# Divided down products: seventeen instead of twelve, every down product one slot later, and the activation's parts made at other places

## The chip, the cores and the metric

One core of one Trainium2 chip runs the kernel. Its engines work side by side, each through its own list of instructions in order: TensorE (PE, with its weight loads on the row PEld), VectorE (DVE), ScalarE (ACT), GpSimd (POOL) and SyncE (SP), which here only starts transfers. They wait for each other by semaphores. The metric is the device time of one execution in microseconds (us), as the median of several runs; before the change it is 137.28 us (three runs, 136.94 to 137.58).

## The reference

Eight batches of 256 tokens with 128 features pass one cross attention and one mixture of experts:

```python
x = x + xattn(layernorm(x), ctx)      # q@Wq.T, k@Wk.T, v@Wv.T; the scores are normalised over
                                      # (query, key) of a batch, softmax, attn @ value @ Wo.T
h = layernorm(x)
shared = swiglu(h @ sw1 + sb1) @ sw2 + sb2
probs = softmax(h @ gate_w + gate_b)  # 8 experts, the best 2 are kept
cw = one_hot(top2) * top2_probs
routed = sum over e of cw[e] * (swiglu(h @ rw1[e] + rb1[e]) @ rw2[e] + rb2[e])
x = x + shared + routed               # swiglu(a, b) = silu(a) * b
```

Inputs and outputs are fp32. Every expert is computed for every token, and the weight `cw` is zero where an expert was not chosen.

## The kernel before

**Tiling.** The 2048 tokens are four chunks of 512 (c = 0 to 3). For each chunk the shared expert and eight routed ones are nine experts (e = 0 to 8). One expert of one chunk is a slot, so that slot n = 9c + e runs from 0 to 35. Token columns are the moving side, 512 at a time, and a product fills one bank of 128 x 512.

**A slot.** TensorE computes the two halves of the hidden product (`hidden(c, e, 0)` and `hidden(c, e, 1)`, called here hid0 and hid1). Each is three products in a reduced fp32 form (fp32r), of head and rest parts: x head by w head, x rest by w head, x head by w rest. ScalarE turns hid0 into `silu` (L555). VectorE multiplies it by the expert's weight (`silu<-silu,cw_all`, L822, here called the scale of the slot, none for e = 0) and then forms `act` = (hid1 + bias) * silu (L830). The down product `down(n)` multiplies `act` by `w2` and adds it to bank OUT_B over the nine experts of the chunk. Just ahead of the one with e = 1 stands one product for the biases (`cw_t,b_parts`).

**Two forms of down.** A plain down product reads `act` and `w_sb` in full fp32 (it shows as two rows of PE). A divided one is three fp32r products: `act_head,w_head`, `act_head,w_rest` and `act_rest,w_head`. For it ScalarE rounds `act` to `act_head` (L547, "head") and VectorE subtracts that from `act` to get `act_rest` (L839, "rest"). The list `DIVIDED` says which slots are divided: 9, 12, 13, 18, 21, 22 and 27 to 32. The last two (34 and 35) are computed straight into token order (`straight_down`).

**Order of work.** Nothing is scheduled by a planner; each engine's program is a loop over the slots, and tables (`PE_AT`, `ACT_AT`, `DVE_AT`, `POOL_AT`) say in which slot and at which place of it the pieces of the attention of the next chunks run. In slot n TensorE does hid0(n), hid1(n), then `down(n - 2)`; in the last slot `down(33)` stands between hid0(35) and hid1(35). ScalarE does silu(n), then head(n - 1) if that slot is divided. VectorE does scale(n), rest(n - 1), act(n); where e is 0 or 1 the rest stands ahead of the scale. Where e = 2 ScalarE begins with `out_bias` of the chunk before, which needs that chunk's last down product.

**Waits that matter.** hid1(n) waits for act(n - 2), since two banks are shared in turn. act(n) waits for down(n - 3), since `act` has three buffers. A divided down waits for its rest. The first down product of a chunk waits for out_bias of the chunk before. The routing of a chunk is a chain: x_head and x_rest (L515, L760), router products, logits, exponential, selection, `cw_cols` (L811), transposes on TensorE (L1062), `cw_rows` (L530), a write to DRAM (L342) and the broadcast reads `cw_all` (L349), for which scale(9c + 1) waits.

Of the kernel before, what the change touches and what calls it, by code (L numbers as in the profile page):

```python
# [24 lines left out]
F32 = mybir.dt.float32  # L25
F32R = mybir.dt.float32r
ALU = mybir.AluOpType
# [3 lines left out]
P = 128  # L31
# [4 lines left out]
def xattn_moe_kernel(nc, x, ctx, wq, wk, wv, wo, gate_w, gate_b, sw1, sb1, sw2, sb2, rw1, rb1, rw2, rb2, out):  # L36
# [14 lines left out]
    with ExitStack() as stack:  # L51
# [84 lines left out]
        silu = sb("silu", [P, 3, N])  # L136
        act = sb("act", [P, 3, N])
        act_head, act_rest = sb("act_head", [P, 3, N], F32R), sb("act_rest", [P, 3, N], F32R)
# [160 lines left out]

        DIVIDED = [n for n in range(NX, LAST - STRAIGHT) if n >= NX * (C - 1) or n % NX in (0, 3, 4)]  # L300
        W2_GROUPS = [(0, 5), (5, NX)]
# [146 lines left out]
        def _(scalar):  # L448
# [96 lines left out]
            def act_heads(n):  # L545
                scalar.wait_ge(act_sb, n + 1)
                copy(act_head[:, n % 3, :], act[:, n % 3, :]).then_inc(act_head_sb, 1)  # L547

# [77 lines left out]
            for n in range(NX * C):  # L626
                c, e = n // NX, n % NX
                if e == 2 and c >= 1:
                    out_bias(c - 1)
                for piece, k in due(ACT_AT, n, 0):  # L630
                    pieces[piece](k)
                if n >= 1:
                    expert_silu(c, e)
                if n - 1 in DIVIDED:
                    act_heads(n - 1)
                if n == 2:
                    w1_heads(3)
                for piece, k in due(ACT_AT, n, 1):
                    pieces[piece](k)
                for piece, k in due(ACT_AT, n, 2):  # L640
                    pieces[piece](k)
                if n in (5, 6):
                    w2_heads(n - 5)
# [3 lines left out]
        def _(dve):  # L647
# [165 lines left out]
            def expert_gate(c, e, between):  # L813
# [10 lines left out]
                for h, cols in parts(n):  # L824
                    if e >= 1:
                        dve.wait_ge(scaled_sb, E * c + e + h)
                    dve.wait_ge(b_ps, n + 1)
                    if n >= 3:
                        dve.wait_ge(y_ps, n - 2)
                    dve.scalar_tensor_tensor(act[:, k, cols], hid(n, 1)[:, cols], b1_cols[:, 1, e:e + 1], silu[:, k, cols],  # L830
                                             ALU.add, ALU.mult).then_inc(act_sb, 1)
# [5 lines left out]
            def act_rests(n):  # L837
                dve.wait_ge(act_head_sb, divided(n))
                dve.tensor_tensor(act_rest[:, n % 3, :], act[:, n % 3, :], act_head[:, n % 3, :].bitcast(F32), ALU.subtract).then_inc(act_rest_sb, 1)  # L839

# [82 lines left out]
            for n in range(NX * C):  # L923
# [3 lines left out]
                run(n, 0)  # L927
                if n - 1 in DIVIDED and e <= 1:
                    act_rests(n - 1)

                def between():
                    if n - 1 in DIVIDED and e >= 2:
                        act_rests(n - 1)
                    run(n, 1)
# [10 lines left out]
        def _(pe):  # L945
# [150 lines left out]
            def down(n):  # L1096
# [17 lines left out]
                else:  # L1114
                    pe.wait_ge(act_sb, n + 1)
                    mm(OUT_B[:, :], w2_sb[:, e, :], act[:, k, :], first, final).then_inc(y_ps, 1)

# [19 lines left out]
            def straight_down(n):  # L1137
                for h, cols in out_parts(C - 1):
                    pe.wait_ge(act_sb, n + 1 + (h if n == LAST else 0))
                    for i in range(cols.start // P, cols.stop // P):  # L1140
                        tile = slice(i * P, (i + 1) * P)
                        last = mm(TILE_BANKS[i][:, 0:D], act[:, n % 3, tile], w2_sb[:, n % NX, :], False, n == LAST)
                        if n == LAST:
# [63 lines left out]
            for n in range(NX * C):  # L1207
# [6 lines left out]
                if n == 1:  # L1214
                    transpose_cw(0)
                if n == LAST:
                    down(n - 2)
                hidden(c, e, 1)
# [9 lines left out]
                run(n, 3)  # L1228
                if 2 <= n < LAST:
                    down(n - 2)  # L1230
                if e == 1 and by_product(c, e):
# [32 lines left out]
```

## Time and profile before

| | |
|---|---|
| median of the runs | 137.28 us |
| the profiled execution | 138.01 us |
| its span | 135.9 us |
| TensorE busy | 128.9 us, 95% |
| VectorE busy | 108.5 us, 80% |
| ScalarE busy | 83.1 us, 61% |

The span runs from the first to the last instruction of the engines, and 2.1 us of the profiled execution lie around it. Ends of matmuls are modelled, so rows of PE overlap; what a product costs is read from the start of one row to the start of the next. Behind a plain down product the first row of the next slot is recorded too early (it starts while the second half of the down product still streams), so the true start of that slot is the start of its second product less 0.23 us.

### The profile page before, as it was taken

Reading aid. Unit: us, or ns where it says so; the run is one execution under the profiler, and the core shown is the slowest. Engines: PE = TensorE matmul, PEld = TensorE weight load, DVE = VectorE, ACT = ScalarE, POOL = GpSimd, SP = SyncE. Lnnn points to the kernel's source line nnn. Section 1 sums busy time; section 2 is a strip of 40 time slices with the busy share of each in tenths; the row PEclk is TensorE's granted clock in tenths of the full one; section 3 lists DMA queues with packets and bytes.
Section 4 is the critical chain, followed back from the end, with each engine's and each line's share of the span. In section 5 each row is a group of like instructions: output and inputs, shape, how many; then the busy total and the mean of one; then the engine's idle time right before and its main releaser. Section 6 shows DMA issues by size and latency. Waiting matters only on the chain.

```text
span 135.9 us, 2098 instructions
## 1 busy us (share of the span) xinstructions
PE 128.9 (95%) x627; PEld 96.5 (71%) x627; DVE 108.5 (80%) x312; ACT 83.1 (61%) x161; POOL 22.8 (17%) x40
## 2 busy tenths in 40 slices
PE   7998998998999999999999899999899999999992
PEld 7775787757776766788678576787458776778862
DVE  1458998777999999879969999639979894899872
ACT  1546869895637459964665269954382785655340
POOL 7142632156260020500400020000400000000000
PEclk9999999999999999999999999999999999999999
DMA  4997400002900000059000002089000023930022
GB/s 117 321 352 206 142 5 2 0 2 83 353 36 0 0 0 2 5 209 384 24 5 0 0 0 77 5 229 391 5 0 2 0 77 116 376 130 0 5 77 77
DMA packets 8828, 12.97 MB, mean 95 GB/s; under 512 B 1321, under 2 KB 6994, under 8 KB 8306
## 3 DMA queue, kind: packets, MB, share of 16 engines
q1 hardware_dynamic: 8242, 12.62, 26.7%
q10 hardware_dynamic: 576, 0.23, 0.7%
q8 instruction: 5, 0.08, 0.2%
q14 instruction: 5, 0.04, 0.1%
HBM read 11.73 MB, written 1.11 MB: 94 GB/s over the span
## 4 chain that ended last, share of the span: by engine, by line
issue 42%; PE 32%; POOL 8%; DVE 6%; ACT 5%; DMA 3%; POOLq 1%; DVEq 0%
PE bank L947 27%; POOL row_powers L379 3%; POOL w_rest L403 3%; DMA cw_all<-cw_dram 2%; POOL ln_rstd L388 2%; PE bank L963 1%; DVE act L830 1%; DMA cw_dram<-cw_rows 1%; POOLq L51 1%; POOL sim_r L394 1%; DVE silu L822 1%; ACT xn L509 1%; DVE act_rest L839 1%; PE bank L1009 1%; DVE x L851 1%
## 5 line engine op out<-in xcount | busy, mean ns | idle before, releaser
L555 ACT ACTIVATE silu<-bank,b_cols 128x512 f32<-128x512 f32 (+1 forms) x37 | 24.9, 676 | 25.1 <-PE bank L947 24.7
L947 PE MATMUL bank<-x_head,w_head 128*128 128x512 f32 x72 | 35.2, 488 | 0.4 <-DVE act L830 0.4
L830 DVE SCALAR_TENSOR_TENSOR act<-bank,b_cols,silu 128x512 f32<-128x512 f32 (+1 forms) x37 | 27.1, 735 | 2.7 <-ACT silu L555 1.7
L947 PE MATMUL bank<-x_head,w_rest 128*128 128x512 f32 x72 | 28.4, 395 | 0.0
L947 PE MATMUL bank<-x_rest,w_head 128*128 128x512 f32 x72 | 28.2, 392 | 0.0
L822 DVE TENSOR_TENSOR silu<-silu,cw_all 128x512 f32<-128x512 f32 (+1 forms) x31 | 20.6, 668 | 4.2 <-DMA cw_all<-cw_dram 2.3
L947 PE MATMUL bank<-act,w_sb 128*128 128x512 f32 x44 | 22.5, 592 | 0.0
L947 PEld LDWEIGHTS bank<-x_head,w_head 128*128 128x128 f32 x72 | 13.6, 189 | 5.8 <-issue 2.6
L947 PEld LDWEIGHTS bank<-x_rest,w_head 128*128 128x128 f32 x72 | 13.6, 189 | 4.6 <-issue 2.9
L947 PEld LDWEIGHTS bank<-x_head,w_rest 128*128 128x128 f32 x72 | 13.5, 188 | 3.1
L839 DVE TENSOR_TENSOR act_rest<-act,act_head 128x512 fp32r<-128x512 f32 x12 | 8.3, 690 | 3.3 <-ACT act_head L547 2.8
L388 POOL TENSOR_TENSOR ln_rstd<-ln_veps,minus_half 128x4 f32<-128x4 f32 (+1 forms) x5 | 5.2, 1037 | 28.8 <-DVE ln_veps L677 28.8
L947 PEld LDWEIGHTS bank<-v_sb,prob_t 128*128 128x128 f32 x64 | 7.7, 191 | 2.7 <-issue 2.2
L947 PEld LDWEIGHTS bank<-act,w_sb 128*128 128x128 f32 x44 | 8.1, 189 | 1.7
L547 ACT CAST act_head<-act 128x512 fp32r<-128x512 f32 x12 | 7.4, 620 | 2.8 <-DVE act L830 2.8
L947 PE MATMUL bank<-v_sb,prob_t 128*128 128x128 f32 x64 | 8.2, 279 | 0.9 <-ACT prob_t L497 0.9
L379 POOL TENSOR_TENSOR row_powers<-ln_veps,powers 128x8 f32<-128x8 f32 x4 | 7.0, 1761 | 11.3 <-DVE ln_veps L677 11.3
L476 ACT ACTIVATE prob<-bank,neg_max,row_scale 128x256 f32<-128x256 f32 x16 | 8.8, 563 | 0.0
L947 PE MATMUL bank<-u_sb,x_t 128*128 128x256 f32 x32 | 7.9, 384 | 0.7 <-ACT x_t L455 0.7
L695 DVE BATCH_NORM_STATS2 sim_stats<-bank 128x6 f32<-128x256 f32 x16 | 6.0, 419 | 2.9 <-PE bank L947 2.8
L509 ACT ACTIVATE xn<-x,ln_shift,ln_rstd 128x128 f32<-128x128 f32 x12 | 4.9, 484 | 4.8 <-DVE ln_shift L685 4.8
L394 POOL TENSOR_TENSOR sim_r<-sim_veps,minus_half 128x2 f32<-128x2 f32 x4 | 2.8, 700 | 27.6 <-DVE sim_veps L724 27.6
(130 smaller groups left out, 212.9 us busy)
## 6 DMA issues: line engine op xcount, KB each, us to landing
cw_all<-cw_dram SPq DMA_DIRECT2D x4, 1024.0 KB, 6.9
cw_all<-cw_dram SPq DMA_DIRECT2D x4, 512.0 KB, 4.9
cw_all<-cw_dram SPq DMA_DIRECT2D x6, 256.0 KB, 3.7
x_sb<-in_x_dram SPq DMA_DIRECT2D x4, 256.0 KB, 3.9
w_sb<-in_L_ffn_rw_dram SPq DMA_DIRECT2D x1, 1024.0 KB, 7.6
ctx_sb<-in_ctx_dram SPq DMA_DIRECT2D x4, 192.0 KB, 4.0
out_dram<-x SPq DMA_DIRECT2D x3, 256.0 KB, 2.2
w_sb<-in_L_ffn_rw_dram SPq DMA_DIRECT2D x1, 512.0 KB, 7.0
```

The source lines that it names most:

```text
L379: pool.tensor_tensor(row_powers[:, c % 2], ln_veps[:, 0, :].unsqueeze(1).broadcast_to([P, 2, TC]), powers[:, :, :], ALU.pow).then_inc(ln_r ...
L388: pool.tensor_tensor(ln_rstd[:, t], ln_veps[:, 1, t], minus_half[:, t], ALU.pow).then_inc(ln_r[1], 1)
L394: pool.tensor_tensor(sim_r[:, :], sim_veps[:, :], minus_half[:, 0:CB], ALU.pow).then_inc(simr_sb, 1)
L476: return scalar.activation(prob[:, j, i, :], early(c)[j][:, i * S:(i + 1) * S], ACT.Exp, bias=neg_max[:, IB * j + i:IB * j + i + 1], scale ...
L509: last = scalar.activation(xn[:, i, :], x1[:, TC * c + i, :], ACT.Identity, bias=ln_shift[:, i:i + 1], scale=ln_rstd[:, i:i + 1])
L547: copy(act_head[:, n % 3, :], act[:, n % 3, :]).then_inc(act_head_sb, 1)
L555: scalar.activation(silu[:, k, cols], hid(n, 0)[:, cols], ACT.Silu, bias=b1_cols[:, 0, e:e + 1]).then_inc(silu_sb, 1)
L695: own(dve.bn_stats(sim_stats[:, IB * j + i].rearrange("p h k -> p (h k)"), scores[:, i * S:(i + 1) * S]))
L822: dve.tensor_tensor(silu[:, k, cols], silu[:, k, cols], cw_all[:, e - 1, cols], ALU.mult).then_inc(scaled_sb, 1)
L830: dve.scalar_tensor_tensor(act[:, k, cols], hid(n, 1)[:, cols], b1_cols[:, 1, e:e + 1], silu[:, k, cols], ALU.add, ALU.mult).then_inc(act_ ...
L839: dve.tensor_tensor(act_rest[:, n % 3, :], act[:, n % 3, :], act_head[:, n % 3, :].bitcast(F32), ALU.subtract).then_inc(act_rest_sb, 1)
L947: return pe.matmul(dst, lhs, rhs, start=start, stop=stop, skip_group_check=True)
```

## The change

Five things change together.

1. The list of divided slots becomes 8 to 11, 16 to 20, and 25 to 32: seventeen instead of twelve. Slots 12, 13, 21 and 22 leave the list; 8, 10, 11, 16, 17, 19, 20, 25 and 26 enter it.
2. Every down product stands three slots behind its expert instead of two. In the last slot both `down(32)` and `down(33)` stand between hid0(35) and hid1(35).
3. `act` gets a fourth buffer, and act(n) waits for down(n - 4). A head waits for the down product that last read its buffer.
4. Heads and rests run two slots behind the expert, except that those of e = 0 stay one slot behind. In a slot with e = 1 there may be two of each, ahead of the scale.
5. `out_bias` moves from e = 2 to e = 3.

```diff
-        act = sb("act", [P, 3, N])
+        act = sb("act", [P, 4, N])
...
-        DIVIDED = [n for n in range(NX, LAST - STRAIGHT) if n >= NX * (C - 1) or n % NX in (0, 3, 4)]
+        DOWN_BEHIND = 3
+        DIVIDED = [n for n in range(NX - 1, LAST - STRAIGHT) if n >= NX * (C - 1) or n % NX in (0, 1, 2, 7, 8)]
+
+        def divided_in(n):
+
+            return [m for m in (n - 2, n - 1) if m in DIVIDED and m == (n - 1 if m % NX == 0 else n - 2)]
...
             def act_heads(n):
                 scalar.wait_ge(act_sb, n + 1)
-                copy(act_head[:, n % 3, :], act[:, n % 3, :]).then_inc(act_head_sb, 1)
+                scalar.wait_ge(y_ps, n - 2)
+                copy(act_head[:, n % 3, :], act[:, n % 4, :]).then_inc(act_head_sb, 1)
...
-                if e == 2 and c >= 1:
+                if e == DOWN_BEHIND and c >= 1:
                     out_bias(c - 1)
...
-                if n - 1 in DIVIDED:
-                    act_heads(n - 1)
+                for m in divided_in(n):
+                    act_heads(m)
...
-                    if n >= 3:
-                        dve.wait_ge(y_ps, n - 2)
-                    dve.scalar_tensor_tensor(act[:, k, cols], hid(n, 1)[:, cols], b1_cols[:, 1, e:e + 1], silu[:, k, cols],
+                    if n >= 4:
+                        dve.wait_ge(y_ps, n - 3)
+                    dve.scalar_tensor_tensor(act[:, n % 4, cols], hid(n, 1)[:, cols], b1_cols[:, 1, e:e + 1], silu[:, k, cols],
                                              ALU.add, ALU.mult).then_inc(act_sb, 1)
...
-                if n - 1 in DIVIDED and e <= 1:
-                    act_rests(n - 1)
+                if e == 1:
+                    for m in divided_in(n):
+                        act_rests(m)
 
                 def between():
-                    if n - 1 in DIVIDED and e >= 2:
-                        act_rests(n - 1)
+                    if e != 1:
+                        for m in divided_in(n):
+                            act_rests(m)
                     run(n, 1)
...
                 if n == LAST:
+                    down(n - 3)
                     down(n - 2)
                 hidden(c, e, 1)
...
-                if 2 <= n < LAST:
-                    down(n - 2)
+                if DOWN_BEHIND <= n < LAST:
+                    down(n - DOWN_BEHIND)
```

What this does to the engines' lists, at three places. On ScalarE in slots 10 to 12 (silu(10) to the copies of chunk 3's inputs) the list before is:

```order
L555 ACTIVATE silu<-bank,b_cols 128x512
L547 CAST act_head<-act 128x512
L563 ACTIVATE out_t<-bank,sb_col 128x512
L555 ACTIVATE silu<-bank,b_cols 128x512 x2
L461 COPY ctx_t<-bank 96x512
L455 COPY x_t<-bank 128x512
```

and now:

```order
L562 ACTIVATE silu<-bank,b_cols 128x512
L554 CAST act_head<-act 128x512 x2
L562 ACTIVATE silu<-bank,b_cols 128x512
L570 ACTIVATE out_t<-bank,sb_col 128x512
L562 ACTIVATE silu<-bank,b_cols 128x512
L554 CAST act_head<-act 128x512
L467 COPY ctx_t<-bank 96x512
L461 COPY x_t<-bank 128x512
```

Slot 10 has a second head (of slot 8), out_bias stands one slot later, and head(10) stands ahead of the two input copies.

On VectorE in slots 14 and 15 (x_rest of chunk 2 to the router's logits) the list before is:

```order
L760 TENSOR_TENSOR x_rest<-bank,x_head 128x512
L695 BN_STATS sim_stats<-bank 128x6 x2
L706 TENSOR_TENSOR sim_sq<-sim_stats 128x8
L708 SCALAR_TENSOR_TENSOR sim_ex<-sim_stats,sim_sq 128x8
L710 TENSOR_TENSOR sim_mom<-sim_stats,row_powers 128x8
L713 TENSOR_TENSOR sim_mom<-sim_ex,row_powers 128x8
L700 TENSOR_REDUCE row_max<-bank 128x2
L822 TENSOR_TENSOR silu<-silu,cw_all 128x512
L839 TENSOR_TENSOR act_rest<-act,act_head 128x512
L830 SCALAR_TENSOR_TENSOR act<-bank,b_cols,silu 128x512
L769 TENSOR_TENSOR logits_part<-bank,gate_b_sb 128x32
```

and now:

```order
L767 TENSOR_TENSOR x_rest<-bank,x_head 128x512
L702 BN_STATS sim_stats<-bank 128x6 x2
L713 TENSOR_TENSOR sim_sq<-sim_stats 128x8
L715 SCALAR_TENSOR_TENSOR sim_ex<-sim_stats,sim_sq 128x8
L717 TENSOR_TENSOR sim_mom<-sim_stats,row_powers 128x8
L720 TENSOR_TENSOR sim_mom<-sim_ex,row_powers 128x8
L707 TENSOR_REDUCE row_max<-bank 128x2
L829 TENSOR_TENSOR silu<-silu,cw_all 128x512
L837 SCALAR_TENSOR_TENSOR act<-bank,b_cols,silu 128x512
L776 TENSOR_TENSOR logits_part<-bank,gate_b_sb 128x32
```

The rest between scale(14) and act(14) is gone.

On TensorE at the end (hid0(35), down products, hid1(35) and the tail) the list before is:

```order
L947 MATMUL bank<-x_head,w_head 128x512
L947 MATMUL bank<-x_rest,w_head 128x512
L947 MATMUL bank<-x_head,w_rest 128x512
L947 MATMUL bank<-act,w_sb 128x512
L947 MATMUL bank<-x_head,w_head 128x512
L947 MATMUL bank<-x_rest,w_head 128x512
L947 MATMUL bank<-x_head,w_rest 128x512
L1132 MATMUL bank<-ident,out_t 128x128 x4
L947 MATMUL bank<-w_sb,act 128x128 x8
```

and now:

```order
L956 MATMUL bank<-x_head,w_head 128x512
L956 MATMUL bank<-x_rest,w_head 128x512
L956 MATMUL bank<-x_head,w_rest 128x512
L956 MATMUL bank<-act_head,w_head 128x512
L956 MATMUL bank<-act_head,w_rest 128x512
L956 MATMUL bank<-act_rest,w_head 128x512
L956 MATMUL bank<-act,w_sb 128x512
L956 MATMUL bank<-x_head,w_head 128x512
L956 MATMUL bank<-x_rest,w_head 128x512
L956 MATMUL bank<-x_head,w_rest 128x512
L1141 MATMUL bank<-ident,out_t 128x128 x4
L956 MATMUL bank<-w_sb,act 128x128 x8
```

A divided down product, which waits for rest(32), now stands ahead of the plain one. On VectorE that rest stands in slot 34 between scale(34) and act(34), behind `final(2)` (the addition `x<-bank,x`), which opens the slot.

## Rows read from the trace of the kernel before

**Rows 1.** The page: engines' busy time, share of the span, instructions.

```profile
PE 128.9 (95%) x627; PEld 96.5 (71%) x627; DVE 108.5 (80%) x312; ACT 83.1 (61%) x161; POOL 22.8 (17%) x40
```

**Rows 2.** Timeline, slots 9 and 11 (start us, us, engine, line, operation).

```profile
55.76 1.02 PE L947 MATMUL bank<-act,w_sb 128*128 128x512 f32 x2
56.85 0.39 PE L947 MATMUL bank<-x_rest,w_head 128*128 128x512 f32 x1
...
62.05 0.39 PE L947 MATMUL bank<-act_head,w_head 128*128 128x512 f32 x1
...
62.73 0.39 PE L947 MATMUL bank<-x_head,w_head 128*128 128x512 f32 x1
```

**Rows 3.** Windows, late slot 3 to late slot 8 (us; busy per engine, clock, DMA).

```profile
39.43:52.96 13.53, 13.47 (x57) 9.09 (x55) 12.72 (x39) 9.09 (x20) 0.76 (x2) 1.00 0.00 0
```

**Rows 4.** Timeline, end of slot 8.

```profile
51.88 1.02 PE L947 MATMUL bank<-act,w_sb 128*128 128x512 f32 x2
...
52.73 0.23 DVE L811 TENSOR_TENSOR cw_cols<-cw_cols 128x64 f32<-128x64 f32 x1
...
53.01 0.65 PE L1062 MATMUL bank<-ident,cw_cols 128*112 128x128 f32 x4
```

**Rows 5.** Timeline, slot 12.

```profile
64.20 0.57 ACT L461 COPY ctx_t<-bank 96x512 f32<-96x512 f32 x1
...
64.98 1.02 PE L947 MATMUL bank<-ctx_t,qk_t 96*128 96x512 f32 x2
...
69.54 0.61 ACT L547 CAST act_head<-act 128x512 fp32r<-128x512 f32 x1
```

**Rows 6.** Timeline, slots 14 to 16.

```profile
75.63 0.68 DVE L822 TENSOR_TENSOR silu<-silu,cw_all 128x512 f32<-128x512 f32 x1
...
76.23 0.68 DVE L839 TENSOR_TENSOR act_rest<-act,act_head 128x512 fp32r<-128x512 f32 x1
...
76.83 0.74 DVE L830 SCALAR_TENSOR_TENSOR act<-bank,b_cols,silu 128x512 f32<-128x512 f32 x1
...
77.06 0.47 PE L947 MATMUL bank<-act_head,w_head 128*128 128x512 f32 x1 [0.30 <-DVE act_rest L839]
...
77.36 0.40 PE L947 MATMUL bank<-act_head,w_rest 128*128 128x512 f32 x1
...
78.04 0.37 PE L947 MATMUL bank<-sim_mom,mean_of_partitions 128*128 128x16 f32 x2
```

**Rows 7.** Timeline, slots 19 to 23.

```profile
91.31 0.69 DVE L822 TENSOR_TENSOR silu<-silu,cw_all 128x512 f32<-128x512 f32 x1 [1.09 <-DMA cw_all<-cw_dram]
...
97.01 0.50 PE L947 MATMUL bank<-x_head,w_head 128*128 128x512 f32 x1 [0.40 <-DVE act L830]
...
102.22 0.25 PE L947 MATMUL bank<-gate_parts,x_head 128*128 128x16 f32 x1 [0.32 <-DVE x_rest L760]
```

**Rows 8.** Timeline, slots 28 to 31.

```profile
116.09 0.69 DVE L822 TENSOR_TENSOR silu<-silu,cw_all 128x512 f32<-128x512 f32 x1 [0.41 <-DMA cw_all<-cw_dram]
...
118.56 0.40 PE L947 MATMUL bank<-cw_t,b_parts 128*128 128x512 f32 x1
...
119.10 0.47 PE L947 MATMUL bank<-act_head,w_head 128*128 128x512 f32 x1
```

**Rows 9.** Timeline, slots 34 and 35.

```profile
126.08 0.39 PE L947 MATMUL bank<-x_head,w_head 128*128 128x512 f32 x1
...
128.09 0.69 DVE L846 TENSOR_TENSOR x<-bank,x 128x512 f32<-128x512 f32 x1 [0.30 <-PE bank L1130]
...
128.59 0.39 PE L947 MATMUL bank<-x_head,w_head 128*128 128x512 f32 x1
...
128.69 0.68 DVE L822 TENSOR_TENSOR silu<-silu,cw_all 128x512 f32<-128x512 f32 x1
...
129.41 0.75 DVE L830 SCALAR_TENSOR_TENSOR act<-bank,b_cols,silu 128x512 f32<-128x512 f32 x1
...
130.37 0.39 PE L947 MATMUL bank<-x_rest,w_head 128*128 128x512 f32 x1
```

More of the change, by code:

```diff
@@ L838, in act_rests @@
                 dve.wait_ge(act_head_sb, divided(n))
-                dve.tensor_tensor(act_rest[:, n % 3, :], act[:, n % 3, :], act_head[:, n % 3, :].bitcast(F32), ALU.subtract).then_inc(act_rest_sb, 1)
+                dve.tensor_tensor(act_rest[:, n % 3, :], act[:, n % 4, :], act_head[:, n % 3, :].bitcast(F32), ALU.subtract).then_inc(act_rest_sb, 1)
             def final(c):
@@ L1115, in down @@
                     pe.wait_ge(act_sb, n + 1)
-                    mm(OUT_B[:, :], w2_sb[:, e, :], act[:, k, :], first, final).then_inc(y_ps, 1)
+                    mm(OUT_B[:, :], w2_sb[:, e, :], act[:, n % 4, :], first, final).then_inc(y_ps, 1)
             def to_tokens(c):
@@ L1141, in straight_down @@
                         tile = slice(i * P, (i + 1) * P)
-                        last = mm(TILE_BANKS[i][:, 0:D], act[:, n % 3, tile], w2_sb[:, n % NX, :], False, n == LAST)
+                        last = mm(TILE_BANKS[i][:, 0:D], act[:, n % 4, tile], w2_sb[:, n % NX, :], False, n == LAST)
                         if n == LAST:
```

## The prediction

> **What bounds the kernel now.** The page comes first. TensorE is busy for 95% of the span, VectorE for 80%, ScalarE for 61% [rows 1], so a shorter product on TensorE should shorten the kernel, as long as nothing else sets its pace. Whether something else does is read from the timeline, by the start of one product and the start of the next. Most of the time TensorE goes from product to product. The places where it waits are few, and VectorE or a chain through it ends them: the transposes of `cw_cols` at 53.01 [rows 4], the divided down product at 77.06, which waits for its rest, and the average at 78.04 [rows 6], hid1(22) at 97.01, which waits for act(20), and the router at 102.22, which waits for x_rest [rows 7]. So two things share the time, TensorE's own work and the date at which VectorE delivers at these points. Work saved ahead of such a point is lost there, unless VectorE gets earlier too.
>
> **The price of a down product.** In slot 9 a plain one starts at 55.76, and the second product behind it at 56.85; less the 0.23 us of one fp32r product between, the plain one took 0.86 us. In slot 11 the three products of a divided one take from 62.05 to 62.73, 0.68 us [rows 2]. Each slot that becomes divided saves 0.18 us of TensorE. The list grows by five, so TensorE's work falls by 5 x 0.18 = 0.9 us. VectorE gets five more rests: between scale and act one costs it 0.48 us, since scale(14), rest, act(14) start 0.60 us apart each [rows 6], while scale(34) and act(34) without a rest start 0.72 us apart [rows 9]. That is 2.4 us, 3.4 us if each counted its whole 0.68 us. ScalarE gets five more heads of 0.61 us [rows 5]. Neither has a price by itself; what each delays has one.
>
> **Three slots behind.** TensorE now does no down product in slot 2 and two in the last slot. From slot 3 on it is 0.86 us early. In slots 3 to 8 VectorE is busy for 12.72 of 13.53 us [rows 3], with the same instructions as before, and its last result, `cw_cols`, is ready at 52.96. TensorE got there at 51.88 + 0.86 = 52.74 and waited [rows 4]. Now it gets there at about 51.9 and waits until the same 53.01. The 0.86 us are gone, and slot 9 starts as before. The down product that was put off is paid in the last slot.
>
> **Slots 10 to 15.** In slot 10 two heads and two rests stand ahead of scale(10). There VectorE waits for `cw_all`, as it did for 1.09 us in slot 19 [rows 7], so I price them at nothing; uncovered, the second rest would cost 0.6 us. In slot 12 head(10) stands ahead of the copy of the transposed context. The copy started at 64.20 and TensorE's projection, which needs it, at 64.98 right behind hid1(12) [rows 5]. With 0.61 us in front the copy ends at 64.20 + 0.61 + 0.57 = 65.38, so the projection starts 0.45 us later. Against it stand the bias product (0.23 us), now in slot 13, and the divided down product (0.18 us): slot 13 starts as before, within 0.1 us. In slot 14 the rest goes from VectorE's row, and act(14) and the logits come 0.4 us earlier (0.48 less the 0.1 of slot 13). On TensorE down(12) is plain and waits for nothing: the wait of 0.30 us at 77.06 [rows 6] goes, 0.18 us is added. The average starts when both the product and the logits are there, at about 77.55 instead of 78.04. Slot 16 starts 0.48 us earlier.
>
> **Slots 16 to 27.** This earliness passes through the exponentials and `cw_cols` into the transfer of `cw_all`. scale(19) started at 91.31 when the transfer landed [rows 7]; now at 90.9, since rest(17) and rest(18), whose heads stand behind head(16) and the two copies of the probabilities on ScalarE, end only then. From there a chain of VectorE work leads to act(20), which hid1(22) waits for. So hid1(22) starts at about 96.6 instead of 97.01, whatever TensorE has saved between: it stands still for 1.0 us there instead of 0.4. Divided down(19) then waits for a rest that ends at about 98.0, which takes back most of the rest; x_rest of chunk 3 is 0.4 us earlier, and so is the router at 102.22. In slot 24 the down product is a plain one instead of a divided one: of 0.4 us 0.2 us are left, through to slot 28.
>
> **Slots 28 to 33.** scale(28) waited for `cw_all` at 116.09 [rows 8]; it is 0.1 to 0.2 us earlier, and so is act(28), which hid1(30) needs. Behind it slot 30 lost 0.54 us between the start of the bias product at 118.56 and that of the divided down product at 119.10, waiting for rest(28) [rows 8]. Now the bias product stands in slot 31 and the rest needed there was made a slot earlier. The wait of 0.31 us goes, the bias of 0.23 us moves. With another 0.18 us saved by divided down(25), slots 32 to 35 start 0.70 us earlier.
>
> **The last slot.** Slot 34 starts at 126.08, `final(2)` on VectorE at 128.09, 2.01 us later, released by TensorE's transposes; slot 35 starts at 128.59, 2.51 us later [rows 9]. Now scale(34) follows `final(2)` by 0.60 us, rest(32) by another 0.60, and it lasts 0.68: rest(32) is ready 3.89 us behind the start of slot 34. TensorE has done hid0(35) at 2.51 + 0.69 = 3.20 us and waits 0.69 us. Before, hid1(35) really started at 130.37 - 0.23 = 130.14, or 1.55 us into slot 35. Now it is 0.69 (hid0) + 0.69 (wait) + 0.08 (first product behind a wait: 0.30 instead of 0.23 us at 77.06 to 77.36 [rows 6]) + 0.68 + 0.86 = 3.00 us. The slot costs 1.45 us more, and what is behind hid1(35) is unchanged.
>
> The Trainium skill ("TensorE: Matmul & The Clock Gate", section "Architectural detail: the array is 16x 32x32, not 1x 128x128") says that the engine's queue can pull a weight load ahead of matmuls in flight. By it the weights would be in place when the wait ends, and the 0.08 us would be nothing: 1.37 us instead of 1.45. Where the row shows a wait, it does not agree; I take the row.
>
> **Sum.** -0.70 + 1.45 = +0.75 us on the profiled execution, 138.01 to 138.76. That execution is 0.73 us above the median; the difference carries over, so the median goes from 137.28 to 138.0. The uncertain terms are bounded: the gain up to slot 34 is nothing if each delay on ScalarE is paid in full, and 2.0 us at most if every wait named above goes (0.3 at 53.01, 0.5 in slot 15, 0.4 in slot 22, 0.3 at the router, 0.3 in slot 30) beside 0.2 of the five products' 0.9 that outlast the plain ones. The last slot is 0.86 (the product alone) to 1.6 us. I take the middle, since each wait was walked through.
>
> **Rivals.**
> - *TensorE's work alone decides.* The waits named move with it, the extra product at the end replaces the missing one at the start, and only 5 x 0.18 us count, with rest(32) early enough: 137.28 - 0.9 = 136.4. The 95% speak for it; against it VectorE's full row in slots 3 to 8 [rows 3], and that `final(2)` holds VectorE up in slot 34. The Trainium skill ("Perfetto Trace Analysis", section "Identifying the Most-Contended Engine") warns that a busy share of matmuls is not a good measure of how near the engine is to its limit. By that rule this case is weaker; the waits in the rows agree with it.
> - *The removed waits are worth more.* The earliness of slot 3 survives slot 8, since `cw_cols` comes earlier as well, or slots 15 and 22 give more than I count: slot 35 starts 1.5 us earlier, not 0.7, and the last slot takes it back: 137.28 - 1.5 + 1.45 = 137.2. For it speaks that many rows of VectorE wait for nothing but their neighbour; against it that these are the same rows as before.
> - *VectorE and ScalarE become late at e = 0 and 1.* The heads and rests of slots 18, 19, 27 and 28 end behind the transfer of `cw_all`, and each of two chunks loses 0.6 us (a rest's place on VectorE) at its second expert: 138.0 + 1.2 = 139.2. It decides if scale(19) no longer starts on the landing but 0.2 us or more behind rest(18). For it: the wait in slot 28 was only 0.41 us [rows 8], less than one rest. Against: the heads of 16 and 17 need only act of two slots before.
>
> **How the numbers follow.** The forecast has a chance of 0.55 with an own range of 137.5 to 138.5; the first rival 0.13, the second 0.17, the third 0.15. About 0.5% (0.69 us) can be told from no change with this kernel: below 136.6 faster, above 137.97 slower. The forecast lies at that bound and gives 0.32 to slower and 0.23 to the same. Slower is 0.32 + 0.15 = 0.47, the same 0.23 + 0.17 = 0.40, faster 0.13. The range of 136.7 to 139.0 leaves out most of the first rival and the end of the third.
>
> **What the profile after would show.** `cw_cols` and the transposes at 53.0 as before, with a longer wait ahead; the projection in slot 12 at 65.4; the average at 77.5; hid1(22) waiting for act(20) for about a microsecond; slots 31 to 33 of about 2.07 us each, six products of 0.23 us and a divided one; slot 35 starting near 127.9; and in it a wait of 0.7 us for rest(32) ahead of the down products, with hid1(35) near 130.9. I am wrong if TensorE doesn't wait in slot 35, or if slot 9 starts early.

## The result, and the profile after

The kernel after takes 138.93 us (median of four runs, 138.5 to 139.47) against 137.35 us (four runs) of the kernel before beside it, a ratio of 1.0115 with a 95% interval of 1.0085 to 1.0146. It is slower, by 1.6 us. A later comparison of the same two kernels (six executions of after, 23 of before) gave 138.5 against 137.31, ratio 1.0096 [1.0076, 1.0116], so 1.2 us. The forecast was 138.0 us, or 0.7 us slower.

| | before | after |
|---|---|---|
| the profiled execution | 138.01 us | 138.77 us |
| its span | 135.9 us | 136.7 us |
| TensorE busy | 128.9 us | 128.3 us |
| VectorE busy | 108.5 us | 111.2 us |
| ScalarE busy | 83.1 us | 85.4 us |

The page's line of busy times answers to [rows 1]:

```profile
PE 128.3 (94%) x632; PEld 97.1 (71%) x632; DVE 111.2 (81%) x317; ACT 85.4 (62%) x166; POOL 22.8 (17%) x40
```

TensorE has less to do and the kernel is longer. VectorE is busy for 2.7 us more, as the prediction priced it (2.4 to 3.4 us), and TensorE for 0.6 us less, where the prediction had 0.9. Neither figure tells the time.

The last slot holds most of the loss. This is the timeline of the kernel after, slot 35, on TensorE (start us, us, engine, line, operation; the bracket is the idle time ahead and what ended it). The same place before the change is in [rows 9]:

```profile
127.73 0.39 PE L956 MATMUL bank<-x_head,w_head 128*128 128x512 f32 x1
127.96 0.39 PE L956 MATMUL bank<-x_rest,w_head 128*128 128x512 f32 x1
128.19 0.40 PE L956 MATMUL bank<-x_head,w_rest 128*128 128x512 f32 x1
129.26 0.47 PE L956 MATMUL bank<-act_head,w_head 128*128 128x512 f32 x1 [0.68 <-DVE act_rest L846]
129.57 0.40 PE L956 MATMUL bank<-act_head,w_rest 128*128 128x512 f32 x1
129.81 0.40 PE L956 MATMUL bank<-act_rest,w_head 128*128 128x512 f32 x1
130.05 1.02 PE L956 MATMUL bank<-act,w_sb 128*128 128x512 f32 x2
...
131.13 0.39 PE L956 MATMUL bank<-x_rest,w_head 128*128 128x512 f32 x1
```

And VectorE beside it, slots 34 and 35:

```profile
127.23 0.69 DVE L853 TENSOR_TENSOR x<-bank,x 128x512 f32<-128x512 f32 x1 [0.51 <-PE bank L1139]
127.83 0.68 DVE L829 TENSOR_TENSOR silu<-silu,cw_all 128x512 f32<-128x512 f32 x1
128.43 0.69 DVE L846 TENSOR_TENSOR act_rest<-act,act_head 128x512 fp32r<-128x512 f32 x1
```

hid0(35) is done at 128.42 (128.19 and the 0.23 us of a product), and the down product starts at 129.26, behind rest(32), which ends at 129.12. hid1(35) starts at 131.13 - 0.23 = 130.90, 3.17 us into the slot, where it was 1.55 before.

### The profile page after: what moved, and what is told of

Its sections match the earlier page's. It is cut to its first block, busy times and chain, and to the rows that moved or that the text cites. A ratio compares the mean times of both kernels' runs of the same rounds, so it can differ in the third digit from the quotient of the medians.

```text
span 136.7 us, 2142 instructions
## 1 busy us (share of the span) xinstructions
PE 128.3 (94%) x632; PEld 97.1 (71%) x632; DVE 111.2 (81%) x317; ACT 85.4 (62%) x166; POOL 22.8 (17%) x40
## 4 chain that ended last, share of the span: by engine, by line
issue 42%; PE 37%; POOL 8%; DVE 6%; ACT 4%; POOLq 1%; DVEq 0%; ACTq 0%
PE bank L956 32%; POOL row_powers L385 3%; POOL w_rest L409 3%; POOL ln_rstd L394 2%; PE bank L972 1%; POOLq L51 1%; POOL sim_r L400 1%; ACT xn L515 1%; DVE silu L829 1%; DVE act_rest L846 1%; PE bank L1018 1%; DVE x L858 1%; PE bank L1139 1%; PE bank L964 1%; PE bank L1048 1%
## 5 line engine op out<-in xcount | busy, mean ns | idle before, releaser
L956 PE MATMUL bank<-x_head,w_head 128*128 128x512 f32 x72 | 33.7, 469 | 0.7 <-DVE act L837 0.5
L956 PE MATMUL bank<-act,w_sb 128*128 128x512 f32 x34 | 17.4, 592 | 0.0
L846 DVE TENSOR_TENSOR act_rest<-act,act_head 128x512 fp32r<-128x512 f32 x17 | 11.4, 686 | 2.9 <-ACT act_head L554 2.9
L554 ACT CAST act_head<-act 128x512 fp32r<-128x512 f32 x17 | 10.1, 618 | 0.0
L956 PE MATMUL bank<-act_head,w_head 128*128 128x512 f32 x17 | 7.1, 416 | 1.3 <-DVE act_rest L846 1.3
```

Source lines behind the costliest of these rows:

```text
L554: copy(act_head[:, n % 3, :], act[:, n % 4, :]).then_inc(act_head_sb, 1)
L846: dve.tensor_tensor(act_rest[:, n % 3, :], act[:, n % 4, :], act_head[:, n % 3, :].bitcast(F32), ALU.subtract).then_inc(act_rest_sb, 1)
L956: return pe.matmul(dst, lhs, rhs, start=start, stop=stop, skip_group_check=True)
```

## The experiments

Where slots are compared between executions, the start of a slot is that of its second product less 0.23 us (the first row behind a plain down product is recorded too early), and it is counted from the start of slot 0. That start itself moves from one execution to the next, ahead of anything that the change touches: 25.13 and 24.76 us in two executions of the kernel before, 24.93 and 25.11 of after, 24.38 in the kernel at the end of this section.

**The two kernels once more.** No edit.

> The kernel before, unchanged, profiled once more. The step from the profiled execution to the median is in question: the changed kernel's profiled execution is 0.76 us above that of before, its median 1.58 us. Theory A (landing): in the profiled execution of before the transfers of cw_all landed late (issue to scale 3.44, 3.69 and 3.20 us in slots 10, 19, 28); in a usual one they land earlier, and the kernel before uses that, since scale(10), scale(19) and scale(28) wait for nothing else. Then this profile has a span near 135.2 us, shorter waits of the three scales for the transfer, and slot 0 starts at 25.05 +-0.1. Theory B (start): the profiled execution lost time before slot 0 (25.05 us). Then slot 0 starts near 24.4 here and everything from there on lasts as long as before. Ratio 1.000 by both.

> The changed kernel, unchanged, timed beside the others with more rounds and profiled again. From the start of slot 9 on, in profiles: the twin of before needs 74.11 us to slot 35, the changed kernel 73.65 us, so it gains 0.32 to 0.46 us and not 0.70; its last slot costs 1.63 us more (slot 35 to the last row 6.82 us against 5.19 us). Together +1.2 to +1.3 us: 138.8 us, a ratio of 1.009. Rival (the first four executions were high by chance, and 0.76 us from the two profiled ones is right): 138.3 us, ratio 1.0055.

Measured: before 137.51 us, ratio to itself 1.0007 [0.9987, 1.0027], span 135.4 us; after 138.5 us, ratio 1.0096, span 137.0 us. So there are two profiled executions of each, and they say which parts of the first comparison repeat:

```
start, counted from slot 0      before         after        difference
                              1st    2nd     1st    2nd     1st    2nd
slot 3                       10.42  10.42    9.55   9.56   -0.87  -0.86
slot 6                       20.45  20.46   20.11  20.10   -0.34  -0.36
slot 9                       29.25  29.25   29.24  29.21   -0.01  -0.04
slot 13                      42.70  42.71   42.77  42.77   +0.07  +0.06
slot 16                      53.22  53.22   52.87  52.85   -0.35  -0.37
scale(19), VectorE           66.18  65.82   65.79  65.75   -0.39  -0.07
slot 20                      66.04  66.05   65.97  65.94   -0.07  -0.11
slot 22                      70.63  70.59   70.10  70.06   -0.53  -0.53
hid1(22)                     71.99  71.62   71.58  71.55   -0.41  -0.07
slot 23                      74.34  73.98   74.27  74.23   -0.07  +0.25
slot 28                      87.73  87.38   87.53  87.50   -0.20  +0.12
slot 32                      96.82  96.62   96.16  96.31   -0.66  -0.31
slot 35                     103.46 103.27  102.80 102.95   -0.66  -0.32
```

On TensorE the two executions of one kernel agree within 0.04 us up to slot 22, but before's differ by 0.37 at hid1(22). What differs ahead of it stands on VectorE. In the second execution of before the scale of slot 19 reads

```profile
90.58 0.69 DVE L822 TENSOR_TENSOR silu<-silu,cw_all 128x512 f32<-128x512 f32 x1 [0.72 <-DMA cw_all<-cw_dram]
91.31 0.75 DVE L830 SCALAR_TENSOR_TENSOR act<-bank,b_cols,silu 128x512 f32<-128x512 f32 x1
```

65.82 us behind slot 0, where the first execution [rows 7] had 66.18. The reads of `cw_all` had been issued at the same time in both (62.48 and 62.49 us behind slot 0). From there to the scale it is 3.70 us in the first execution, 3.33 in the second, and 3.30 in the kernel with three slots behind and the old list below. So the transfer had landed 0.36 us late in the execution on which the prediction was built, and hid1(22), which hangs on that scale by way of act(20), waited. Hid1(22) stands 5.79 to 5.81 us behind scale(19) in all four executions of the two kernels. In the second execution TensorE's timeline at hid1(22) has no such wait:

```profile
95.80 0.40 PE L947 MATMUL bank<-x_head,w_rest 128*128 128x512 f32 x1
96.28 0.50 PE L947 MATMUL bank<-x_head,w_head 128*128 128x512 f32 x1
96.61 0.39 PE L947 MATMUL bank<-x_rest,w_head 128*128 128x512 f32 x1
```

By slot 35 0.19 us of that lateness are left. After's two executions differ too, by 0.15 us in slot 30: scale(28) starts 90.86 us behind slot 0 in the first and 90.99 in the second, and slot 35 at 102.80 and 102.95. In the next experiment, whose slots up to 32 are those of after, slot 35 starts at 102.94. So half of the 0.66 us that the first pair shows as won by slot 35 is the spread of single executions, and the second pair's 0.32 us is the better figure for the change.

**rest(32) one slot behind.** The kernel after, with the head and the rest of slot 32 made in slot 33, so that VectorE has rest(32) ready long before slot 35.

```diff
-            return [m for m in (n - 2, n - 1) if m in DIVIDED and m == (n - 1 if m % NX == 0 else n - 2)]
+            return [m for m in (n - 2, n - 1) if m in DIVIDED and m == (n - 1 if m % NX == 0 or m == 32 else n - 2)]
```

> The changed kernel, but head(32) and rest(32) are made one slot behind the expert (in slot 33) instead of two. My account of the last slot: the wait for rest(32) of 0.7 us and the 0.08 us of the first product behind it go, nothing else changes: 0.7 to 0.8 us less than the changed kernel, 138.1 to 138.2 us, a ratio to before of 1.006. Rival (VectorE only moves its lateness): slot 33 has two rests, act(33) and final(2) come later, and hid1(35) starts within 0.2 us of the changed kernel's 130.9: 138.9 us.

Measured: 137.65 us, ratio 0.9999 [0.9972, 1.0025]. TensorE's timeline, slot 35:

```profile
128.06 0.39 PE L956 MATMUL bank<-x_head,w_rest 128*128 128x512 f32 x1
128.29 0.39 PE L956 MATMUL bank<-act_head,w_head 128*128 128x512 f32 x1
128.52 0.39 PE L956 MATMUL bank<-act_head,w_rest 128*128 128x512 f32 x1
128.75 0.39 PE L956 MATMUL bank<-act_rest,w_head 128*128 128x512 f32 x1
128.98 1.02 PE L956 MATMUL bank<-act,w_sb 128*128 128x512 f32 x2
```

The down product follows hid0(35) without a gap. From the start of slot 35 to the end of the last addition it is 5.88 us, against 6.82 of after and 5.19 of before (in both executions of each). So the wait and its trail cost 0.94 us, and the extra divided product 0.69. All slots ahead are unchanged: slot 35 starts at 102.94. Of the ratio 1.0096 nothing measurable is left. The expectation of 0.7 to 0.8 us less had the sign and was low: the traces give 0.94 us and the medians 1.1 (1.2 above before, now 0.1), and the expected ratio of 1.006 lies outside the interval. By its trace this kernel should still be 0.36 us slower than before (108.82 us from slot 0 to the last addition, against 108.46), which is just outside the interval too. That difference stays open.

**Three slots behind, with the old list.** The kernel after, with the twelve divided slots of before and heads and rests one slot behind.

```diff
-        DIVIDED = [n for n in range(NX - 1, LAST - STRAIGHT) if n >= NX * (C - 1) or n % NX in (0, 1, 2, 7, 8)]
+        DIVIDED = [n for n in range(NX, LAST - STRAIGHT) if n >= NX * (C - 1) or n % NX in (0, 3, 4)]
...
-            return [m for m in (n - 2, n - 1) if m in DIVIDED and m == (n - 1 if m % NX == 0 else n - 2)]
+            return [m for m in (n - 1,) if m in DIVIDED]
...
-                if e == 1:
+                if e <= 1:
                     for m in divided_in(n):
                         act_rests(m)
 
                 def between():
-                    if e != 1:
+                    if e >= 2:
                         for m in divided_in(n):
                             act_rests(m)
```

> Part one alone: every down product three slots behind, four act buffers, out_bias at e = 3; the twelve divided slots and the places of heads and rests are those of before. My account: the 0.86 us won at slot 3 are lost at the transposes of cw_cols in slot 8, the bias product's move wins 0.3 us in slot 30, and the last slot has one more divided product, 0.68 us, with no wait ahead of it: +0.4 us, 137.7 us, ratio 1.003. Rival (TensorE's work alone decides): the product moved from the start to the end costs nothing: 137.3, ratio 1.000.

Measured: 138.18 us, ratio 1.0037 [1.0017, 1.0056], as expected. Its slot 35 starts 103.01 us behind slot 0, and its last slot has no wait (5.9 us to the end). Set beside the kernel above (102.94), it tells what the new list with its heads two slots behind brings over the old one with heads one slot behind, when the down products of both stand three slots behind: in the traces 0.07 us, in the medians 0.5 us, both less than the 0.9 us of TensorE's work saved. The two intervals overlap, so the second figure is not told from the first.

**The list alone.** The kernel before, with the new list and nothing else, and then the same without slot 8.

```diff
-        DIVIDED = [n for n in range(NX, LAST - STRAIGHT) if n >= NX * (C - 1) or n % NX in (0, 3, 4)]
+        DIVIDED = [n for n in range(NX - 1, LAST - STRAIGHT) if n >= NX * (C - 1) or n % NX in (0, 1, 2, 7, 8)]
```

> Part two alone: the seventeen divided slots, with down products two slots behind and heads and rests one slot behind, as before. TensorE's work falls by 0.9 us. My account: it is lost at the waits for act and rest in slots 10 to 30, of which the dense groups of divided slots (8 to 11, 16 to 20, 25 to 32) make more: between -0.3 and +0.6 us, ratio 0.998 to 1.004, with no extra in the last slot. Rival (the list is what costs): the heads and rests one slot behind hold up act at e = 0 to 2, and the ratio is 1.008 or more.

> The list of seventeen without slot 8, two slots behind, heads and rests one behind. With slot 8 in the list TensorE waited 2.4 us in slot 10 for the rest part of w2 and its clock fell. If that one wait made the 5.6 us, this kernel is at 137.5 to 138 us, ratio 1.000 to 1.004. Rival: heads one slot behind at e = 0 to 2 hold up the probability copies, act and the input copies of chunk 3 (the wait for ctx_t was 1.5 us), and 1 to 2 us remain: ratio 1.008 to 1.015.

Measured: 1.041 [1.0354, 1.0466] with slot 8, 1.0298 [1.0269, 1.0327] without. Both expectations missed by far: I had the rests as hidden. The rival of the first (1.008 or more) came true; that of the second (1.008 to 1.015) had the sign and was too small. With slot 8, TensorE's timeline in slot 10, and VectorE beside it:

```profile
57.79 0.39 PE L947 MATMUL bank<-x_head,w_rest 128*128 128x512 f32 x1
60.55 0.50 PE L947 MATMUL bank<-act_head,w_head 128*128 128x512 f32 x1 [2.37 <-DVE w_rest L835]
60.89 0.40 PE L947 MATMUL bank<-act_head,w_rest 128*128 128x512 f32 x1
61.13 0.41 PE L947 MATMUL bank<-act_rest,w_head 128*128 128x512 f32 x1
61.36 3.58 PE L947 MATMUL bank<-v_sb,prob_t 128*128 128x128 f32 x16
```

```profile
58.49 0.74 DVE L830 SCALAR_TENSOR_TENSOR act<-bank,b_cols,silu 128x512 f32<-128x512 f32 x1
59.15 1.35 DVE L835 TENSOR_TENSOR w_rest<-w_sb,w_head 128x1152 fp32r<-128x1152 f32 x1
```

Divided down(8) needs the rest of the experts' second weights (`w_rest`), which VectorE makes only behind act(9), while TensorE is already in slot 10. Three slots behind, down(8) stands in slot 11 and finds it made. A second cost follows the wait in this execution. Two windows of it (start and end, length, busy time and rows of PE, PEld, DVE, ACT and POOL, then the granted clock, the DMA share and GB/s):

```profile
60.00:64.00 4.00, 3.45 (x16) 3.31 (x17) 2.54 (x5) 0.69 (x1) 0.00 (x0) 0.67 1.04 371
64.00:68.00 4.00, 4.00 (x22) 3.43 (x22) 2.86 (x14) 1.47 (x3) 0.22 (x1) 0.90 0.17 72
```

TensorE had stood still for 2.4 us, and then ran in part at 1.2 instead of 2.4 GHz. From the first of the attention's sixteen small products at 61.36 to the next slot at 64.60 it is 3.24 us, and 1.70 in the kernel before at full clock (58.88 to 60.58). This is not so in every execution. Three of the six have a mean granted clock of 0.988 and take 144.1 to 145.0 us, like the profiled one; the other three have 1.000 and take 142.5. So the fall of the clock is worth about 2 us where it comes, and the waits alone 5 us.

Without slot 8 the wait is another one. ScalarE's timeline in slot 12, and TensorE's:

```profile
63.25 0.69 ACT L555 ACTIVATE silu<-bank,b_cols 128x512 f32<-128x512 f32 x1 [0.59 <-PE bank L947]
66.68 0.62 ACT L547 CAST act_head<-act 128x512 fp32r<-128x512 f32 x1 [2.74 <-DVE act L830]
67.20 0.57 ACT L461 COPY ctx_t<-bank 96x512 f32<-96x512 f32 x1
```

```profile
67.83 1.12 PE L947 MATMUL bank<-ctx_t,qk_t 96*128 96x512 f32 x2 [3.05 <-ACT ctx_t L461]
```

Head(11) stands ahead of the copy of the context, and waits for act(11), which VectorE delivers only behind a row of layer norm work, scale(11) and rest(10). In the kernel after the head at this place is head(10), whose act was made a slot before, and it costs 0.61 us and no wait. Two more waits, 0.73 us at 89.28 and 1.32 at 99.19, are both for a rest. So the list needs more distance: each part of the change alone is slower than before, and with everything a slot later the list no longer costs 3%. Which share of that belongs to the down products three slots behind, and which to the heads two slots behind, no run tells apart; the wait of 3.05 us is the heads'.

**Without slots 19 and 20.** The kernel with rest(32) early, and these two slots taken off the list.

```diff
-        DIVIDED = [n for n in range(NX - 1, LAST - STRAIGHT) if n >= NX * (C - 1) or n % NX in (0, 1, 2, 7, 8)]
+        DIVIDED = [n for n in range(NX - 1, LAST - STRAIGHT) if (n >= NX * (C - 1) or n % NX in (0, 1, 2, 7, 8)) and n not in (19, 20)]
```

> The changed kernel with head(32) and rest(32) in slot 33, and slots 19 and 20 taken off the list (fifteen divided). TensorE has 2 x 0.18 = 0.36 us more work. Chain account: in slot 22 the wait for rest(19) (0.55 us) goes, the transposes start when xn is there, and x_rest of chunk 3 comes 0.48 us earlier without rest(20) ahead of act(22): the router at 101.36 starts 0.3 to 0.45 us earlier, 137.3 us, ratio 0.997. Rival (TensorE's work decides): 0.36 us later than with nineteen and twenty divided: 138.0 us, ratio 1.0025.

Measured: 137.13 us, ratio 0.9993 [0.9978, 1.0008], between the two expected ratios (0.997 and 1.0025). TensorE does 0.36 us more, and yet slot 24 starts at 77.13 instead of 77.67 behind slot 0 and slot 35 at 102.28 instead of 102.94. Most of it is in slot 22, here in the timeline of after:

```profile
95.49 0.40 PE L956 MATMUL bank<-x_head,w_rest 128*128 128x512 f32 x1
96.40 0.50 PE L956 MATMUL bank<-x_head,w_head 128*128 128x512 f32 x1 [0.51 <-DVE act L837]
...
97.98 0.47 PE L956 MATMUL bank<-act_head,w_head 128*128 128x512 f32 x1 [0.38 <-DVE act_rest L846]
```

The second wait is gone without divided down(19). In this one trace the two divided slots cost 0.66 us net of what they save. The gain up to slot 24 repeats in the next kernel, which leaves the two slots out as well (77.13). The medians, each against its own before, show 0.3 us less, and the ratios less than 0.1, inside their intervals. So the traces show that divided slots 19 and 20 bring nothing, and the times do not settle what they cost.

**Catching up.** Three slots behind until down(19), then two: down(19) stands between hid0(22) and hid1(22), where TensorE waits for act(20) anyway; down(20) follows hid1(22), and the last slot is as before. Heads and rests from slot 20 on run one behind, `out_bias` of the last chunk stands at e = 2 again, and slots 19, 20, 25 and 26 are off the list.

```diff
...
+        DIVIDED = [*range(8, 12), *range(16, 19), *range(NX * (C - 1), LAST - STRAIGHT)]
...
+                if n == 22:
+                    down(19)
                 if n == LAST:
-                    down(n - 3)
                     down(n - 2)
                 hidden(c, e, 1)
...
-                if DOWN_BEHIND <= n < LAST:
+                if DOWN_BEHIND <= n < 22:
                     down(n - DOWN_BEHIND)
+                elif 22 <= n < LAST:
+                    down(n - 2)
```

> Down products three slots behind up to down(19), two behind from down(20) on: slot 22 does down(19) between hid0(22) and hid1(22), where TensorE waits 0.7 us for act(20), and down(20) behind hid1(22). Divided are 8 to 11, 16 to 18 and 27 to 32 (thirteen); heads and rests from slot 20 on one slot behind; out_bias in slot 29 for the last chunk. Chain account: the product put off at the start is done in a wait, so the last slot is that of before, and slot 24 starts 0.5 to 0.8 us earlier than before, of which 0.4 to 0.7 us stay to the end: 136.9 to 137.2 us, ratio 0.995 to 0.997. Rival: the plain down(19) delays hid1(22) past act(20) by 0.3 us and the rest is lost in slot 30's wait for rest(28): ratio 1.000.

Measured: 136.9 us against 137.31, ratio 0.9972 [0.9956, 0.9988]: 0.3% faster than before, as expected (0.995 to 0.997), and 1.6 us faster than after. TensorE's timeline, slot 22:

```profile
95.13 0.40 PE L956 MATMUL bank<-cw_t,b_parts 128*128 128x512 f32 x1
95.37 1.02 PE L956 MATMUL bank<-act,w_sb 128*128 128x512 f32 x2
...
96.46 0.39 PE L956 MATMUL bank<-x_rest,w_head 128*128 128x512 f32 x1
96.68 0.39 PE L956 MATMUL bank<-x_head,w_rest 128*128 128x512 f32 x1
96.92 1.02 PE L956 MATMUL bank<-act,w_sb 128*128 128x512 f32 x2
```

No bracket stands there: the bias product and the plain down product fill the time in which hid1(22) waited. Slot 35 starts at 102.81 behind slot 0, 0.46 us earlier than in before's second execution, and the last slot costs nothing more than before (5.19 us).

## Why the prediction was right in sign and half in size

**Slots 3 to 9: the sum right, the place wrong.** Slot 3 is early by 0.87 us (0.86 predicted), and slot 9 by nothing. The transposes stand at 52.80, against 53.01 [rows 4], which is the 0.20 us by which the whole execution began earlier. VectorE is busy for 12.72 us in the window of [rows 3], moved by the same 0.20 us, to the hundredth what it was. One detail was wrong: the earliness was not kept until the transposes, and there is no longer wait ahead of them. It was lost in steps, 0.34 us being left at slot 6 and nothing at slot 7, so there is more than one place ahead of slot 9 where TensorE follows VectorE. At one of them it waits for VectorE in after, and did not in before:

```profile
47.73 0.36 PE L956 MATMUL bank<-sim_mom,mean_of_partitions 128*128 128x16 f32 x2 [0.28 <-DVE logits L778]
```

**Slot 12: right.** Counted from slot 0 the projection moved from 39.85 [rows 5] to 40.21, by 0.36 us instead of 0.45, since a head in front of a copy moves it by 0.51 us (64.00 to 64.51) and not by the whole 0.61. ScalarE and TensorE of after:

```profile
64.00 0.61 ACT L554 CAST act_head<-act 128x512 fp32r<-128x512 f32 x1
64.51 0.58 ACT L467 COPY ctx_t<-bank 96x512 f32<-96x512 f32 x1
```

```profile
65.14 1.12 PE L956 MATMUL bank<-ctx_t,qk_t 96*128 96x512 f32 x2 [0.20 <-ACT ctx_t L467]
```

Slot 13 starts 0.07 us later than before, as priced (within 0.1).

**Slot 15: right in kind, a little small.** The average starts behind a plain down product and no wait:

```profile
76.55 1.02 PE L956 MATMUL bank<-act,w_sb 128*128 128x512 f32 x2
77.50 0.36 PE L956 MATMUL bank<-sim_mom,mean_of_partitions 128*128 128x16 f32 x2
```

It starts at 77.50, with 77.55 predicted, but this execution began 0.20 us earlier as a whole. Counted from slot 0 it is 52.57, where 52.42 was predicted and 52.91 was before. Slot 16 is 0.35 us early, with 0.48 predicted.

**Slots 19 to 23: the step that failed.** The prediction set scale(19) at 90.9, because rest(17) and rest(18) end only then. That is 65.77 us behind slot 0, and it starts at 65.79, so this was right. What failed is the start of the comparison: the prediction counted this as 0.4 us won against 91.31 and let the same 0.4 us pass to hid1(22) and the router, but 91.31 was a late landing. Against the second execution of before scale(19) has moved by 0.03 us (0.07 in the second pair), and hid1(22) from 71.62 to 71.58, though TensorE reaches slot 22 by 0.53 us earlier. VectorE's timeline of after:

```profile
88.11 0.75 DVE L837 SCALAR_TENSOR_TENSOR act<-bank,b_cols,silu 128x512 f32<-128x512 f32 x1
89.50 1.29 DVE L846 TENSOR_TENSOR act_rest<-act,act_head 128x512 fp32r<-128x512 f32 x2 [0.65 <-ACT act_head L554]
90.72 0.68 DVE L829 TENSOR_TENSOR silu<-silu,cw_all 128x512 f32<-128x512 f32 x1
```

The rests wait 0.65 us for a head, and end at about the time at which the transfer landed in the second execution of before. The reads of `cw_all` were issued 62.13 us behind slot 0, 0.36 us earlier than there, so the 0.35 us won in slot 15 did reach the transfer. With the same 3.33 us to the scale it would have landed at 65.46 (an estimate), and scale(19) starts 0.33 us later, behind the rests. No run takes these two rests away and keeps slot 15 early, so the loss of the 0.35 us here is read from this trace and not shown by an experiment. At hid1(22) TensorE stands still for 0.68 us (95.49 to 96.40, less the 0.23 of a product), not 1.0. The rest(19) behind it, predicted to end at 98.0, holds down(19) until 97.98; that was seen, and with hid1(22) as late as before it makes slot 23 0.25 us later than in before's second execution. At slot 28 the kernel after is 0.20 us early by the first pair, as predicted, and 0.12 us late by the second.

**Slots 28 to 35: right in kind.** In the first execution scale(28) stands directly behind its rests too:

```profile
114.58 1.29 DVE L846 TENSOR_TENSOR act_rest<-act,act_head 128x512 fp32r<-128x512 f32 x2 [0.33 <-ACT act_head L554]
115.79 0.69 DVE L829 TENSOR_TENSOR silu<-silu,cw_all 128x512 f32<-128x512 f32 x1
```

The wait in slot 30 [rows 8] is gone, and between slots 28 and 32 0.46 us are won in the first pair and 0.43 in the second, where the prediction had 0.5. Slot 35 was to start near 127.9 and starts at 127.73, which is 102.8 us behind slot 0 by both. Between the second executions the gain up to there is 0.32 us, not 0.70.

**The last slot: the mechanism right, the term too small.** 1.63 us instead of 1.45 (6.82 - 5.19). The wait from the end of hid0(35) to the down product is 129.26 - 128.42 = 0.84 us, and the prediction had 0.69 for it and 0.08 for the first product behind a wait. Rest(32) is done at 128.43 + 0.69 = 129.12, or 3.91 us behind the start of slot 34 (125.21; 3.89 was worked out); TensorE starts 0.14 us after that. I had let the waiting product start at the end of the row that it waits for. The first product again takes 0.31 us to the next start. Its weight load starts only behind the wait:

```profile
129.23 0.19 PEld L956 LDWEIGHTS bank<-act_head,w_head 128*128 128x128 f32 x1 [1.08 <-issue]
```

The Trainium skill's rule on weight loads pulled ahead ("TensorE: Matmul & The Clock Gate", section "Architectural detail: the array is 16× 32×32, not 1× 128×128") agrees with the trace where products follow each other, as the weights of the product at 127.96 are loaded from 127.73 on. Across this wait it does not, and the term does not vanish.

**The sum: carried to the wrong base.** -0.70 + 1.45 was +0.75, and the two profiled executions differ by 0.76 us (138.01 to 138.77). That agreement is luck: from slot 0 on the first pair gives -0.66 + 1.63 = +0.97 us, and after's execution happened to begin 0.20 us earlier. The prediction said that "the difference carries over" to the median, though the profiled execution of before was 0.73 us above its own. Of this surplus 0.37 us lay ahead of slot 0 and 0.19 between slots 0 and 35, as the two executions of before in the table show. After's first profiled execution has no such surplus; it is 0.16 below its median, and its second is 0.64 above its own (139.14 and 138.5). One profiled execution tells a difference of this size only from slot 0 on, and not to better than 0.3 us. Sum by the second pair: -0.32 + 1.63 = +1.31 us, beside 1.2 us in the later comparison of medians and 1.6 in the first.

**The rivals.** TensorE's work alone (136.4) is out: 0.6 us less of it came with more time. The removed waits worth more (137.2) is out, since slot 35 is 0.3 to 0.7 us early and not 1.5. The third, VectorE and ScalarE late at e = 0 and 1, has its sign in the traces: scale(10), scale(19) and, in the first execution, scale(28) follow the rests and not the transfer (scale(10) at 60.49, right behind two rests that start at 59.20). The 0.2 us behind rest(18) that it asked for are not there. Scale(10) and scale(19) start no later than the landings of before did, and scale(28) at 90.86 and 90.99 us behind slot 0, beside 90.96 and 90.77. So its price of 0.6 us in each of two chunks is not there; what it did was to eat the earliness of slot 15. The first time, 138.93, lies nearer to its 139.2 than to the forecast, the later one, 138.5, nearer to the forecast.

## What to carry to other kernels

Before the wait rows of one profiled execution are given a price, see how that execution stands to the median of its kernel: if it is slower by as much as the effect that is worked out, a wait on a transfer in it may be this execution's alone, and a change that "removes" it wins nothing. A second profiled execution shows which waits repeat. A cheaper form of an instruction that needs two helpers on other engines is only cheaper where both helpers' queues have room; its list of places has to be checked place by place against what stands behind each helper. Work put off at the start, where there is slack, and paid in the last slot, where there is none, is a loss: hand the distance back at a place where the engine waits anyway, as in slot 22 here.

## What the runs showed of the hardware

In one execution a wait of 2.4 us in the middle of dense work was followed by a granted clock of 0.67 between 60 and 64 us, and small products took 3.24 us instead of 1.70. Three of the six executions of that kernel had no such fall, with a mean granted clock of 1.000. A wait of 3.05 us at another place (the list without slot 8, up to 67.83) was followed by a granted clock of 1.00 in the profiled execution, but two of that kernel's four executions have a mean of 0.976. So whether these waits cost the clock changes from one execution of a program to the next. Three fp32r products took 0.68 us where one fp32 product took 0.86. The weight load of a product that waits for VectorE started only after the wait (at 129.23, with rest(32) done at 129.12), and such a product took 0.30 to 0.34 us to the next start instead of 0.23. The landing of the broadcast `cw_all` varied by 0.36 us between two executions of one program, counted from slot 0, and the start of slot 0 by up to 0.75 us over all of them, while TensorE's slots up to the first such landing that mattered repeat to 0.04 us.
